# A fused attention and expert kernel: another order of work on every engine in the attention phase

## The diff under test

The attention phase is written anew in its order. `step(j)` runs for 8 batches only, and the drain is a list of its own that takes the last two batches together. On TensorE the retention product leads the iteration, and both output halves of `down` advance between the blocks of `hidden`. On VectorE a layer norm's statistics (`stats_*`) and its chain are apart, the chain is 16 instructions in one piece (18 before, beside the statistics), and the statistics of a batch's input are taken an iteration earlier. On ScalarE `tanh` of the next batch ends the iteration, and gelus go in pairs. The router logits of a batch are made one or two iterations later. The removed lines are in the listing above; this is the core of the added ones:

```diff
-def ln_stats(V, dve, sem, seen, tiles, st, mv, rstd, nmr, fillers=0, filler=None, between=None):
+def ln_chain(V, dve, sem, seen, st, mv, rstd, nmr):
...
+    if seen:
+        after_last()
+    link(V.tensor_tensor(diff, mean_e, mean_o, ALU.subtract))
+    link(V.tensor_tensor(total, mean_e, mean_o, ALU.add))
+    link(V.tensor_tensor(sq, sq_e, sq_o, ALU.add))
+    after_last()
+    link(V.scalar_tensor_tensor(out=diff, in0=diff, scalar=0.25 * D, in1=diff, op0=ALU.mult, op1=ALU.mult))
+    after_last()
+    link(V.scalar_tensor_tensor(out=var, in0=diff, scalar=D * EPS, in1=sq, op0=ALU.add, op1=ALU.add))
+    after_last()
+    link(V.tensor_scalar(rstd.bitcast(U32), var.bitcast(I32), -0.5, RSQRT_SEED, ALU.mult, ALU.add))
     for _ in range(3):
+        after_last()
+        link(V.scalar_tensor_tensor(out=half, in0=rstd, scalar=0.5 / D, in1=rstd, op0=ALU.mult, op1=ALU.mult))
+        after_last()
+        link(V.tensor_tensor(half, half, var, ALU.mult))
+        after_last()
+        link(V.scalar_tensor_tensor(out=rstd, in0=half, scalar=1.5, in1=rstd, op0=ALU.subtract, op1=ALU.mult))
+    after_last()
+    link(V.scalar_tensor_tensor(out=nmr, in0=total, scalar=-0.5, in1=rstd, op0=ALU.mult, op1=ALU.mult))
+    assert k[0] == seen + LINKS
...
         @block.vector
...
+            def step(j):
+                mid, tail, more = j >= 1, j >= 2, j + 1 < B
+                m, t = j - 1, j - 2
+                if tail:
+                    stats_2(t)
                 if tail or more:
+                    chain_b(j, slice(LOW.start if tail else HIGH.start, HIGH.stop if more else LOW.stop))
+                if mid:
+                    g_low(m, 0)
+                scan(j)
+                if j == 1:
+                    weights_low(3, w2, w2_raw)
+                if mid:
+                    g_low(m, 1)
+                if tail:
+                    scaled(t)
+                    new_h(t)
+                rows_of(j)
+                if mid:
+                    g_low(m, 2)
+                stats_1(j)
+                if mid:
+                    g_low(m, 3)
+                if tail:
+                    stats_z(t, HIGH)
+                if mid:
+                    g_low(m, 4)
+                chain_a(j, slice(LOW.start, HIGH.stop if tail else LOW.stop))
+                if mid:
+                    g_low(m, 5, 6)
+                if tail:
+                    keep_z(t, j, HIGH)
+                if more:
+                    x_low(j + 1)
+                if j == 0:
                     weights_low(2, w1, w1_raw)
+                if mid:
+                    g_low(m, 7)
+                if j + 2 < B:
+                    stats_x(j + 2)
+                if mid:
+                    residual(m, 0)
+                    residual(m, 1)
+                h1_low(j, 0)
+                h1_low(j, 1)
             dve.wait_ge(h_first, 16)
+            stats_x(0)
+            chain_b(-1, HIGH)
             weights_low(1, ret_w, ret_raw)
             dve.wait_ge(consts[2], 16)
             V.tensor_scalar(cols[:, 4, :], cols[:, 0, :], 0.5, None, ALU.mult).then_inc(b_ret_halved, 1)
+            stats_x(1)
+            x_low(0)
             dve.wait_ge(halves_made, 1)
+            for j in range(B):
+                step(j)
+            dve.wait_ge(lg_kept, ROUTED_FIRST)
+            scores()
+            stats_2(B - 2)
+            chain_b(B, LOW)
+            g_low(B - 1, 0, 1, 2)
+            dve.wait_ge(masks_made, NE + 3)
+            choose()
+            g_low(B - 1, 3, 4, 5, 6, 7)
+            residual(B - 1, 0)
+            place(0)
+            place(1)
+            dve.sem_inc(routed, 1)
+            residual(B - 1, 1)
+            stats_2(B - 1)
+            chain_b(B + 1, LOW)
+            scaled(B - 2)
+            new_h(B - 2)
+            stats_z(B - 2, LOW)
+            scaled(B - 1)
+            new_h(B - 1)
+            stats_z(B - 1, HIGH)
+            chain_a(B, slice(LOW.start, HIGH.stop))
+            keep_z(B - 2, B, LOW)
+            keep_z(B - 1, B, HIGH)
+            dve.wait_ge(sh_high, 1)
+            V.tensor_tensor(sh_w[1][:], raw[:, 0:W_SH], sh_w[0][:].bitcast(F32), ALU.subtract)
...
         @block.scalar
...
+            def step(j):
+                mid, tail, more = j >= 1, j >= 2, j + 1 < B
+                m, t = j - 1, j - 2
+                if mid:
+                    gelu_of(m, 0, 1)
+                if j >= 4:
+                    logits(j - 4)
+                if tail:
+                    n2_rows(t)
+                if mid:
+                    gelu_of(m, 2, 3)
+                if more:
+                    x_of(j + 1)
+                if j == 0:
                     A.activation(w2[0][:], w2_raw, ACT.Copy).then_inc(w_high, 1)
                 if mid:
+                    gelu_of(m, 4, 5)
+                if more:
+                    x_high(j + 1)
+                if mid:
+                    gelu_of(m, 6, 7)
+                h1n_of(j)
                 if tail:
+                    z_of(t, j, HIGH)
+                h1_of(j, 0)
+                if tail:
+                    z_columns(t, Y)
+                h1_of(j, 1)
                 if more:
+                    gate(j + 1)
             for j in (3, 4):
                 act.wait_ge(consts[j], 16)
+            x_of(0)
             x_high(0)
             A.activation(w1[0][:], w1_raw, ACT.Copy).then_inc(w_high, 1)
             act.wait_ge(b_ret_halved, 1)
+            gate(0)
+            for j in range(B):
+                step(j)
+            act.wait_ge(route_step, 2)
+            A.activation(rt["sc"][:, 0:ROUTED_FIRST * TB, :], lg_rows[:, 0:ROUTED_FIRST * TB, :], ACT.Exp).then_inc(r_exp, 1)
+            A.activation(primer[:], ident[0:1, 0:1], ACT.Gelu_apprx_tanh)
+            gelu_of(B - 1, 0, 1)
+            logits(B - 4)
+            n2_rows(B - 2)
+            gelu_of(B - 1, 2, 3, 4, 5, 6, 7)
+            for b in range(ROUTED_FIRST):
+                z_staging(b)
+            n2_rows(B - 1)
+            logits(B - 3)
+            act.wait_ge(next_loaded, 32)
+            A.activation(sh_w[0][:], raw[:, 0:W_SH], ACT.Copy).then_inc(sh_high, 1)
+            z_of(B - 2, B, LOW)
+            z_of(B - 1, B, HIGH)
+            z_columns(B - 2, X)
+            z_columns(B - 1, Y)
+            logits(B - 2, 1)
+            logits(B - 1, 0, 1)
...
         @block.tensor
...
+            def down(b, n, *ks):
                 for k in ks:
+                    pe.wait_ge(g_split, b * FB + k + 1)
+                    if k == 0 and b:
+                        pe.wait_ge(r2_ready, b * DC)
+                        if n == 0 and b >= 3:
+                            pe.wait_ge(lg_kept, b - 2)
                     mm = product(psG[:, n, 0:SEQ], w2, (slice(None), k, slice(n * P, (n + 1) * P)),
                                  g_hi[:, k, :], g_lo[:, k, :], k == 0, k == FB - 1)
...
+            def turn_rows(b, freed, count):
+                pe.wait_ge(r2_ready, (b + 1) * DC)
+                pe.wait_ge(freed, count)
+                to_tokens(r2T).then_inc(r2_turned, 1)
...
+            def step(j):
+                mid, tail, more = j >= 1, j >= 2, j + 1 < B
+                m, t = j - 1, j - 2
+                retention(j)
+                if j == 1:
+                    pe.wait_ge(w_low, 2)
+                if mid:
+                    hidden(m, 0, 1)
+                if j >= 4:
+                    logits(j - 4)
+                if j == 1:
+                    pe.wait_ge(w_low, 3)
+                if mid:
+                    hidden(m, 2, 3)
+                    down(m, 0, 0)
+                turn_ret(j)
+                if mid:
+                    down(m, 0, 1)
+                    down(m, 1, 0)
+                    hidden(m, 4, 5)
+                    down(m, 1, 1, 2)
+                    hidden(m, 6)
+                if more:
+                    turn_x(j + 1)
+                if mid:
+                    down(m, 0, 2)
+                    hidden(m, 7)
+                    down(m, 1, 3)
+                    down(m, 0, 3)
+                    down(m, 1, 4)
+                    down(m, 0, 4, 5, 6)
+                    down(m, 1, 5)
+                turn_h1(j)
+                if mid:
+                    down(m, 0, 7)
+                if tail:
+                    turn_z(t, psY)
+                if mid:
+                    down(m, 1, 6, 7)
                     if tail:
+                        turn_rows(m, z_copied, t + 1)
                     else:
+                        turn_rows(m, r_ready, j + 1)
             pe.wait_ge(consts[4], 16)
+            turn_x(0)
             pe.wait_ge(w_low, 1)
+            for j in range(B):
+                step(j)
+            hidden(B - 1, 0, 1)
+            logits(B - 4)
+            hidden(B - 1, 2, 3)
+            down(B - 1, 0, 0, 1)
+            hidden(B - 1, 4)
+            down(B - 1, 0, 2)
+            hidden(B - 1, 5)
+            down(B - 1, 0, 3)
+            hidden(B - 1, 6)
+            down(B - 1, 0, 4)
```

(211 more changed lines are left out.)

314 lines of the change are left out of this document (36 added, 278 removed).

## The computation

```python
def _L0_attn_ref(x, W_ret, b_ret, ln1_scale, ln1_bias, W1, b1, W2, b2, ln2_scale, ln2_bias):
    sig = jax.nn.sigmoid(jnp.einsum('bsh,hk->bsk', x, W_ret) + b_ret)
    def ema_step(carry, s_t):
        xi = 0.5 * s_t + 0.5 * carry
        return (xi, xi)
    _, ret = jax.lax.scan(ema_step, jnp.zeros((x.shape[0], x.shape[2]), x.dtype), jnp.transpose(sig, (1, 0, 2)))
    retention_output = jnp.transpose(ret, (1, 0, 2))
    h = _layernorm(x + retention_output, ln1_scale, ln1_bias)
    ffn = jnp.einsum('bsf,fh->bsh', jax.nn.gelu(jnp.einsum('bsh,hf->bsf', h, W1) + b1), W2) + b2
    return _layernorm(h + ffn, ln2_scale, ln2_bias)
...
    h = h + _L0_attn_ref(_layernorm(h, axis=-1), L0_attn_W_ret, ...)
    h = h + _L0_ffn_ref(_layernorm(h, axis=-1), L0_ffn_gate_w, ...)
```

## The kernel as it stood

| | before |
|---|---|
| median of 3 runs | 665.41 us (664.57 to 666.09) |
| profiled execution: time, span | 664.81 us, 663.1 us |
| TensorE matmul busy | 495.5 us (75%) |
| VectorE busy | 454.3 us (69%) |
| ScalarE busy | 283.9 us (43%) |
| granted TensorE clock, whole span | 0.886 |

### Its profile

One profiled execution on the slowest core, in us unless ns is written; L12 is line 12 of the kernel. 1 busy time (PEld: TensorE's weight loads), 2 busy tenths in 40 slices (PEclk: granted clock), 3 DMA queues, 4 the chain that ended last, 5 costly groups with the idle time before them and its releaser, 6 DMA issues. The chain is left out here.

```text
span 663.1 us, 11716 instructions
## 1 busy us (share of the span) xinstructions
PE 495.5 (75%) x4596; PEld 461.9 (70%) x4596; DVE 454.3 (69%) x1199; ACT 283.9 (43%) x487; POOL 118.1 (18%) x125
## 2 busy tenths in 40 slices
PE   0035533398889898998961578489999999997995
PEld 0024522397878798887961468489999999897994
DVE  5999925776786967868778375337565666557786
ACT  1511114465775777676663351013444443331110
POOL 1000000000000000000005677400000000037774
PEclk9985555589999999999995588889999999999898
DMA  5942125142101101100001322471666563234444
GB/s 165 417 183 51 37 61 149 24 120 48 25 9 18 24 1 25 15 11 1 1 0 40 135 95 96 116 168 32 167 159 147 148 150 91 59 97 139 142 120 136
DMA packets 44043, 60.10 MB, mean 91 GB/s; under 512 B 13144, under 2 KB 37849, under 8 KB 43736
## 3 DMA queue, kind: packets, MB, share of 16 engines
q1 hardware_dynamic: 35112, 43.59, 23.3%
q0 software_dynamic: 7808, 15.67, 9.5%
q10 hardware_dynamic: 1072, 0.15, 0.1%
HBM read 32.19 MB, written 27.26 MB: 90 GB/s over the span
## 5 line engine op out<-in xcount | busy, mean ns | idle before, releaser
L1403 ACT ACTIVATE silu_g<-psGU 128x384 f32<-128x384 f32 (+1 forms) x64 | 33.9, 531 | 114.7 <-PE psGU L1473 114.7
L366 PE MATMUL psK<-pw_re,l 64*32 64x64 f32 x896 | 26.3, 308 | 61.1 <-DVE pw_im L313 38.5
L1118 POOL DMA_INDIRECT expert_rows<-ring,slot_in x48 | 51.9, 1081 | 93.0 <-DVEq L687 75.7
L1286 DVE TENSOR_TENSOR act_a<-silu_g,psGU 128x384 f32<-128x384 f32 (+1 forms) x64 | 38.6, 602 | 36.1 <-ACT silu_g L1403 36.0
L366 PEld LDWEIGHTS psK<-pw_re,l 64*32 64x32 f32 x896 | 18.0, 140 | 63.8 <-issue 63.8
L1471 PE MATMUL psGU<-job_x_hi,sh_w 128*128 128x384 f32 x128 | 47.0, 367 | 19.2 <-DVE act_a L1286 11.3
L1266 POOL DMA_INDIRECT ring<-expert_out,slot_out x24 | 25.9, 1079 | 172.6 <-DMA expert_out<-y_out 165.6
L777 ACT ACTIVATE g<-psF,b 128x384 f32<-128x384 f32 x64 | 37.6, 587 | 38.0 <-PE psF L896 37.8
L894 PE MATMUL psG<-sh_w,w 128*128 128x384 f32 x128 | 45.1, 352 | 10.7 <-DVE sh_w L611 10.5
L894 PE MATMUL psF<-h_hi,w 128*128 128x384 f32 x128 | 46.7, 365 | 4.8 <-DVE h_lo L642 3.1
L1471 PE MATMUL psGU<-job_x_hi,ex_w 128*128 128x480 f32 x128 | 49.9, 390 | 0.0
(11 more groups left out here) (222 smaller groups left out, 1503.7 us busy)
## 6 DMA issues: line engine op xcount, KB each, us to landing
expert_rows<-H SPq DMA_DIRECT2D x10, 768.0 KB, 17.6
xin<-expert_rows SPq DMA_DIRECT2D x8, 960.0 KB, 11.4
expert_out<-y_out SPq DMA_DIRECT2D x16, 480.0 KB, 3.8
raw<-in_ex_w SPq DMA_DIRECT2D x8, 768.0 KB, 7.6
H<-in_ln_bias POOLq DMA_DIRECT2D x8, 384.0 KB, 7.4
out<-H SPq DMA_DIRECT2D x8, 384.0 KB, 2.9
raw<-in_raw_w SPq DMA_DIRECT2D x1, 2304.0 KB, 10.1
ssm_kernel<-k_out SPq DMA_DIRECT2D x16, 128.0 KB, 2.2
```

The source lines that it names most:

```text
L366: mm = pe.matmul(psK[32 * j:32 * j + 32, half, k % 4, g * NB:(g + 1) * NB], l4[o][r, slot, col].rearrange("p c a -> p (c a)"), (pw_re, pw_ ...
L1118: G.indirect_dma_start(out=xs[:, :], out_offset=bass.IndirectOffsetOnAxis(ap=slot_in[:, k, b * TB + t:b * TB + t + 1], axis=0), in_=z_stag ...
L1286: V.tensor_tensor(act_a[par][:, 0:w], silu_g[par][:, 0:w], psGU[:, 2 * par + 1, 0:w], ALU.mult).then_inc(a_ready, 1)
L1403: A.activation(silu_g[par][:, 0:w], psGU[:, 2 * par, 0:w], ACT.Silu).then_inc(silu_ready, 1)
```

## Expected

The prediction took TensorE to bound the attention phase, with about 2.4 us of waits per iteration as the ceiling. 665.4 us less 11 us is 654.5; a microsecond and a half for stalls makes 656 us, range 649 to 666.

## Measured

Faster: a run takes 2.4% less time than it did.

The kernel takes 649.44 us (649.12 to 652.26) against 665.38 us (664.57 to 666.09) of the kernel before on the same chip: 15.9 us less, ratio 0.9756 (95% interval 0.9732 to 0.9780). The profiled executions have spans of 647.9 us and 663.1 us. The prediction was 656 us in a range of 649 to 666 us, so the measured time lies at its lower end.

The account below looks back on a forecast made before the run.

Parts of the forecast that it names:

- the other case: VectorE's two one-piece chains each hold back low parts or h1 for 3 us: 1 us more per iteration, 671 us; slower: 0.16.
- 0.8 us was said: Full flow, TensorE: turning r2T directly after the second product's last block waits for one residual, some 0.8 us.
- the ceiling of 2.4 us per iteration: Full flow: TensorE is busy 24.7 of 27.10 us, so only about 2.4 us of waits per iteration can go.
- the 1.8 us taken of it: Full flow: filling TensorE's waits gives 25.3 us per iteration, 1.8 less, in six full iterations: 11 us.
- the drain, 0 to 2 us expected: End of the attention phase: GpSimd done some 9 us earlier, but ScalarE's logits end it near the same distance: 0 to 2 us.
- the 5 us that the placing frees: Drain: the router's two placing steps leave the path from last residual to scaling; two batches sharing the last norm take 5 us back.
- the start: First full iteration: gains nothing, since its third block now waits for the low part of W2.
- a microsecond and a half for stalls: Whole kernel: allowance for stalls of a microsecond and a half, bringing 654.5 us to 656 us.

## Review

### Why the prediction came out as it did

**The main cause.** TensorE, which works through its list in order, stood in front of operands that other engines had not made yet, while matmuls that could have run stood behind. The change puts blocks of both output halves of the second product at those places. In full flow an iteration (one batch's share of the pipeline) went from 27.25 to 24.50 us, at the granted clock of 1.00 both times. With nothing but the TensorE order of the second product put back into the new kernel, it took 669.99 us in place of 649.4, with 27.51 us per iteration. With nothing but four blocks moved in the old kernel, it took 657.29 us in place of 666.5, with 25.88 us per iteration. The new kernel with its halves apart but four blocks of the second half moved forward in the same way, and two behind the transposing of z, took 25.82 us per iteration, so the new orders of the other engines gave almost nothing in the flow by themselves. Which of them the full interleaving needs was not tried.

**Right: full flow is bound by TensorE's waits, and the order of blocks takes them away.** The prediction said that VectorE's two layer norm chains in one piece would hold back nothing, and gave the other case (1 us more per iteration, 671 us) little weight. After the change TensorE waited in full flow for one thing only, the residual (`r2T`) that it transposes next: 3.6 us in five iterations, 0.7 us each, where 0.8 us was said. The chain with its two extra instructions back in left the iteration at 24.49 us.

**Mis-sized: the ceiling of 2.4 us per iteration, and the 1.8 us taken of it.** The prediction took TensorE's busy time, 24.7 of 27.1 us, as work, so that 2.4 us at most could go, and counted on 25.3 us per iteration. The gain was 2.75 us, over that ceiling. The step that failed is that reading of busy time as work. A matmul is recorded with 0.34 us while the next starts 0.17 us after it; each stop leaves such a tail, counted as busy, and the first matmul behind a stop is recorded longer (0.44 us). With fewer stops the same 152 records are busy for 23.79 us and no longer for 24.88, and the iteration of 24.50 us is shorter than what had been taken for pure work. The Trainium skill, page "Perfetto Trace Analysis", section "Identifying the Most-Contended Engine", says that matmul busy time is no good measure of how close a kernel is to its limit, "because pipelined PE instructions look smaller in the trace", and to take the FLOPs done and the busy time of the weight loads instead. On the measure the traces agree: weight loads were busy for 23.21 us of an iteration before and 23.33 us after, and by them 4.0 us were free before and 1.2 us after, as an estimate. On the direction they do not: here a matmul is recorded longer, 0.34 us, than the 0.17 us it costs.

**Mis-sized: the drain, 0 to 2 us expected, 4.9 us measured.** The prediction said that two batches passing the last norm together take back the 5 us that the placing frees. That was right: from the end of the last residual to the last logits it took 25.6 us before and 26.1 us after. It also saw that GpSimd's scatters would come earlier, but took the logits (368.7 us) and the last scatter's instruction (371.85 us) as about equally late; this is the step that failed. The next phase waited for the scatter's data: they landed at 373.3 us, and it started at 374.43 us, 5.7 us after the last logits; after the change it started 0.3 us after them. So GpSimd's side had cost over 5 us. Placing moved forward in the old kernel made it 3.7 us faster, although its logits came 1.95 us later. Placing moved back in the new kernel made it 4.1 us slower (3.0 us when each is set against the old kernel on its own chip); the last data then landed at 361.0 us, and the next phase started 1.1 us later, at 362.09 in place of 357.84 us.

**Right: the start.** The first full iteration was to gain nothing because its third block now waits for the low part of W2 (the second product's weights). It does, 4.6 us, and `tanh` of batch 2, the cut between start and full flow, comes 0.8 us later than before. That is no firm difference: in another run of a program that is the same up to there it came 1.4 us earlier than in this one.

**Not in the sum: what the new order gives back.** From `tanh` of batch 7, where full flow ends, to the end of its last residual it takes 3.3 us more. One block of the first product (1.05 us) and one batch's logits (1.25 us) lie in this stretch that lay ahead of it before. TensorE's waits in it are 5.9 us against 5.6: the longest, 3.0 us, is for the low part of block 3, which VectorE makes only after the router's choice, and 1.5 us are for the residual behind the placing. Behind the wait of 3.0 us the granted clock was 0.50 for 3.05 us, and matmuls started 0.32 us apart in place of 0.17 to 0.18; that cost some 1.4 us, by an estimate from these distances. The expert phase takes 1.4 us more in the profiled run. Its code is the same in every kernel here, and its time from the first work to the end of the span lay between 288.3 and 290.8 us in the eight profiled runs, so the 1.4 us need not come from the change; what makes them was not tried.

In sum the prediction had 11 us in the flow, 0 to 2 in the drain, and a microsecond and a half for stalls. The traces have 15.8 and 4.9, less 0.8, 3.3 and 1.4. The measured 649.44 us is 6.6 us below the 656 us forecast and close to the lower end of the range: both gains were taken too small, and the losses around them made up for only part of it.

### What to carry to other kernels

An engine that runs in order should have, at each wait for another engine, independent work of its own in front; for an accumulated product in two output halves, half 1's early blocks are such work, and four moved blocks bought 9 us of the 16. Count the stops by the distance of instruction starts, not by busy time, before naming a ceiling. At the end of a phase look at which engine is last and at the gap from each engine's last work to the next phase, and free the short chain (here the router's placing) that a slow queue waits for. Where that queue issues transfers, take the landing of the last one as its end, not its last instruction.

### What the runs showed of the hardware

Where GpSimd's indirect scatters were what the end of the phase waited for, the next phase started 1.1 us after the last scatter's data had landed. In the kernel before, and in the one with four blocks moved, the last scatter landed 2.4 us after its issue and the gap behind its instruction was 2.6 us; with placing late in the new kernel it landed 4.1 us after its issue and the gap was 4.3 us. With the logits last, the next phase started 0.3 us after them. Why one scatter took 1.7 us longer to land was not tried.

Of GpSimd's scatter instructions, most are recorded with 0.97 us at 1.27 us distance, but single ones took up to 3.87 us. Each of the long ones started while VectorE ran a subtraction or another operation of two inputs in SBUF, and ended 0.83 to 0.85 us after that one's end. The two longest of the new kernel, each ahead of its scatter:

```profile
345.73 3.35 DVE L727 TENSOR_TENSOR sh_w<-raw,sh_w 128x3072 fp32r<-128x3072 f32 x1
346.56 3.36 POOL L1136 DMA_INDIRECT expert_rows<-ring,slot_in  x1 [0.30 <-issue]
...
379.90 1.75 DVE L1334 TENSOR_TENSOR ex_w<-raw,ex_w 128x1536 fp32r<-128x1536 f32 x1
380.10 2.40 POOL L1136 DMA_INDIRECT expert_rows<-ring,slot_in  x1 [0.30 <-issue]
```

In the eight traces this holds for all 60 scatters of `expert_rows` over 1.3 us. A scatter that had started before such an operation was not lengthened (the one at 345.29 us, 0.97 us long, while VectorE's started at 345.73 us), nor were those 27 that started while VectorE ran a `TENSOR_TENSOR` with an input in PSUM. So the length depends on where the scatter falls: 2.40 us for the one at 380.10 us in the new kernel, 1.36 us for its counterpart in the old one, which started 1.25 us into a VectorE operation of 1.76 us. This does not account for the expert phase's 1.4 us: with the halves apart that phase took 289.6 us with none over 1.4 us, and with the chain of 18 it took 288.4 us with one of 1.88 us.
